# Attention and mixture-of-experts layer: the first batch's attention starts at once, and routing work is spread over three unrolled batches

## Chip, core and metric

The kernel runs on one core of one Trainium2 chip, as one launch. The time is the device time of that launch in microseconds (us). A core has a matrix engine (TensorE, PE in the rows), a vector engine (VectorE, DVE), a scalar engine (ScalarE, ACT), GpSimd (POOL) and a sync engine (SyncE, SP) that issues DMAs; ScalarE and GpSimd issue DMAs too. PE's results go to PSUM, 8 banks of 512 words on each of 128 partitions.

## What is computed

```python
x  = L0_attn_hidden_states            # (8, 256, 256) f32, 2048 rows of 256
xn = _layernorm(x)                    # per row
# attention: 8 batches x 8 pairs of heads (two softmax maps each), head size 128
qkv = xn @ Wqkv_w.T + Wqkv_b
p = softmax(q1 @ k1.T) - lam * softmax(q2 @ k2.T)   # causal, 256 x 256
o = rmsnorm(p @ v) * subln_w * (1 - LAMBDA_INIT)
s = o @ out_w.T + out_b
# feed-forward: 8 experts, each row goes to its two best
logits = xn @ gate_w.T ; top_k(2) ; softmax
out[t] += routes[t, e] * (silu(x @ w_in_gate[e].T) * (x @ w_in_up[e].T)) @ w_out[e].T
result = x + s * silu(out + bias)
```

Every product is made of three f16 matmuls: each operand is held as a high and a low f16 part (high x high, low x high, high x low).

## The kernel before

Each engine has its own instruction stream, written by hand; semaphores order the streams. Nothing is scheduled by a tool: what stands first in the code of an engine is done first on it.

**The start.** SP loads x (four pieces of four 128-row tiles), Wqkv (four pieces, one for each group of heads) and Wo (four pieces). DVE takes mean and variance of all 16 tiles (L1192 to L1198), GpSimd the power -0.5 (L601), DVE normalises (L1170), ACT writes the high halves (L949), DVE the low halves (L1178). PE transposes all rows through PSUM (L744), ACT copies them to SBUF (L958), SP stores those of batches 1 to 7 to DRAM (L414). PE makes the routing logits beside that (`logits`), DVE chooses two experts per row (L1249 to L1266), PE counts rows per expert (L860 to L865), and DVE works out a slot for each row (L1276 to L1301). The weights are split into high (`wq_hi` on ACT, L963) and low parts (`wq_lo` on DVE, L1184; the last quarter on GpSimd, L688 to L691), those of Wo by GpSimd and ACT. Only then does `steps` begin.

**Attention: 32 steps.** A step is one batch b and one group g of two pairs of heads, n = 4b + g: step 0 to 3 are batch 0, steps 4 to 27 are a loop over batches 1 to 6, steps 28 to 33 are written out. Each step holds, in this order on PE: scores of n, projections for n+1 (key, query, value, query: `proj` pieces 0 to 3), weighting of values for n-1, output projection for n-2. DVE's step begins with the low halves of the probabilities (`p_lo`, L1373) and of the outputs (`o_lo`, L1361), then the row maxima (`maxima`, L1342), which I use as the mark of a step. It goes on with the low halves of the projections (`project_lo`, L1230), a slab of expert weights (`gu_lo`, L1441), the value bias (L1243), coefficients (L1381 on), `combine` and `mean_square`; then `beside`, and last `project_lo(b, g, 3)`, for which PE waits before the second half of the next scores. ACT does the high halves (`project_hi`, L999; `value_hi`, L1010), exponentials (L1025), squares (L1052), and `normalise` (L1066). GpSimd does the low half of v (`value_lo`, L648) and a power (`root`, L669). SP issues four DMA transposes a step (L433) and, at g == 2, loads the next batch's transposed x into the one buffer `xT` (L418), after all projections from it.

**Dispatch.** In steps 0 to 3 GpSimd also sends each row to its two slots by indirect DMA (L623, eight in a step) and seven blocks of padding (L637, at most two in a step). The low half of v has one buffer `v32`, so DVE's value bias waits for GpSimd's `value_lo` of the step before. In step 4 ACT writes the first expert weights over the rows' space (`gu_hi`, L1076), after

```python
eng.wait_ge(s_scat_out, 16 * (2 * NT + NPAD))
```

that is, when all 39 scatters have landed. The experts' tiles (39 of them) follow attention, then a last pass writes the output.

## Time and profile before

| | us |
|---|---|
| median of 3 runs (792.05 to 794.67) | 793.98 |
| the profiled execution: its own time | 794.25 |
| its span, first to last instruction | 792.5 |
| PE busy | 645.5 (81%) |
| DVE busy | 526.5 (66%) |
| ACT busy | 457.9 (58%) |
| GpSimd busy | 208.8 (26%) |

The span and the engines' rows come from the profiled execution, whose time is 1.75 us more than its span. PE is the busiest engine, but a share over the whole span mixes three stages: the start, attention, and the experts. In what follows a stage is read by its own rows.

### The profile page before, as it was taken

How to read it: one execution, taken by the hardware profiler on the slowest of the kernel's cores; microseconds unless marked ns; L12 is line 12 of the kernel's file. 1: busy time of each engine (PE TensorE's matmuls, PEld its weight loads, DVE VectorE, ACT ScalarE, POOL GpSimd, SP SyncE). 2: the span in 40 equal slices, each digit the busy share in tenths (PEclk: the TensorE clock that was granted, in tenths of full speed). 3: DMA queues.
4: the chain of work that ended last, by engine and by line, in shares of the span. 5: the costliest groups of instructions: out<-in, count | busy, mean ns of one | idle time of the engine just before them, and what ended most of it. 6: DMA issues, size and time to landing. Idle time of an engine off the chain costs nothing.

```text
span 792.5 us, 17996 instructions
## 1 busy us (share of the span) xinstructions
PE 645.5 (81%) x5461; PEld 508.2 (64%) x5462; DVE 526.5 (66%) x1190; ACT 457.9 (58%) x1344; POOL 208.8 (26%) x196
## 2 busy tenths in 40 slices
PE   0735679499999999999999997464999999999910
PEld 0524567388888888889888886332566666666610
DVE  5896566388888889888898898336344444444426
ACT  2923455588888888988989998234222322322301
POOL 3681777311111211112111111230111111111124
PEclk9877788699999999999999999877999999999975
DMA  9611367357445364563644657776465555555484
GB/s 310 261 28 53 84 138 138 70 77 165 88 110 132 72 166 83 112 137 66 171 80 110 143 93 143 198 174 201 96 122 107 120 119 109 118 119 109 105 286 176
DMA packets 222852, 102.87 MB, mean 130 GB/s; under 512 B 205984, under 2 KB 210336, under 8 KB 222560
## 3 DMA queue, kind: packets, MB, share of 16 engines
q1 hardware_dynamic: 218064, 91.08, 50.6%
q0 software_dynamic: 3744, 10.27, 3.9%
q10 hardware_dynamic: 1008, 1.07, 0.5%
q8 instruction: 19, 0.31, 0.2%
q14 instruction: 17, 0.14, 0.1%
HBM read 37.55 MB, written 16.29 MB: 68 GB/s over the span
## 4 chain that ended last, share of the span: by engine, by line
PE 46%; issue 15%; DVE 14%; ACT 9%; POOL 8%; DMA 6%; SPq 1%; DVEq 0%; POOLq 0%; ACTq 0%
PE PS L721 15%; PE PS L722 15%; PE PS L723 15%; POOL xrow_dram L623 4%; DMA WK<-WK 3%; POOL rm L669 2%; DVE WK L1230 2%; POOL WK L648 1%; ACT WK L1052 1%; ACT WK L1025 1%; ACT WK L1066 1%; DVE mx L1343 1%; ACT WK L999 1%; DMA GU<-in_x 1%; DVE GU L1536 1%
## 5 line engine op out<-in xcount | busy, mean ns | idle before, releaser
L721 PE MATMUL PS<-W,WK 128*128 128x256 f16 (+1 forms) x579 | 161.2, 278 | 35.5 <-DMA WK<-WK 20.9
L722 PE MATMUL PS<-W,WK 128*128 128x256 f16 (+1 forms) x579 | 161.3, 279 | 0.0
L723 PE MATMUL PS<-W,WK 128*128 128x256 f16 (+1 forms) x579 | 161.2, 278 | 0.0
L721 PE MATMUL PS<-WK 128*128 128x128 f16 (+1 forms) x448 | 118.5, 264 | 48.6 <-DVE WK L1230 32.1
L722 PE MATMUL PS<-WK 128*128 128x128 f16 (+1 forms) x448 | 118.7, 265 | 0.0
L723 PE MATMUL PS<-WK 128*128 128x128 f16 (+1 forms) x448 | 118.6, 265 | 0.0
L999 ACT ACTIVATE WK<-PS,qkb 128x256 f16<-128x256 f32 x192 | 82.4, 493 | 53.4 <-PE PS L723 52.8
L721 PE MATMUL PS<-WK,W 128*128 128x256 f16 x384 | 108.4, 282 | 0.8 <-DVE W L1184 0.8
L722 PE MATMUL PS<-WK,W 128*128 128x256 f16 x384 | 108.0, 281 | 0.0
L723 PE MATMUL PS<-WK,W 128*128 128x256 f16 x384 | 107.8, 281 | 0.0
L1025 ACT ACTIVATE WK<-PS,ngm 128x128 f32<-128x128 f32 (+1 forms) x256 | 103.8, 447 | 1.3 <-DVE ngm L1347 1.3
L1230 DVE SCALAR_TENSOR_TENSOR WK<-PS,qkb,WK 128x256 f16<-128x256 f32 x192 | 83.3, 475 | 22.2 <-ACT WK L999 19.0
L1114 ACT ACTIVATE WK<-PS 128x704 f32<-128x704 f32 x39 | 29.5, 756 | 108.5 <-PE PS L723 108.5
L669 POOL TENSOR_TENSOR rm<-ms,half_c 128x4 f32<-128x4 f32 x32 | 38.3, 1196 | 204.4 <-DVE ms L1411 204.4
L1511 DVE SCALAR_TENSOR_TENSOR WK<-PS,WK 128x704 f32<-128x704 f32 x39 | 34.7, 891 | 85.0 <-ACT WK L1114 85.0
L705 POOL DMA_INDIRECT y_dram<-WK x39 | 37.6, 965 | 202.6 <-DVE WK L1503 202.3
L721 PEld LDWEIGHTS PS<-W,WK 128*128 128x128 f16 x579 | 57.7, 100 | 50.2 <-ACT WK L999 17.5
L721 PE MATMUL PS<-GU,WK 128*128 x234 | 85.9, 367 | 3.2 <-DVE WK L1511 3.2
L722 PE MATMUL PS<-GU,WK 128*128 x234 | 86.0, 367 | 0.0
L723 PE MATMUL PS<-GU,WK 128*128 x234 | 85.5, 365 | 0.0
L721 PEld LDWEIGHTS PS<-WK 128*128 128x128 f16 x448 | 44.9, 100 | 56.0 <-issue 37.2
L1066 ACT ACTIVATE WK<-PS,rc 128x256 f16<-128x256 f32 x128 | 53.3, 474 | 25.5 <-DVE rc L1424 25.4
(187 smaller groups left out, 1439.3 us busy)
## 6 DMA issues: line engine op xcount, KB each, us to landing
stage<-in_wgu SPq DMA_DIRECT2D x16, 704.0 KB, 4.3
GU<-in_wqkv SPq DMA_DIRECT2D x4, 1024.0 KB, 14.0
GU<-y_dram SPq DMA_DIRECT2D x8, 512.0 KB, 7.2
WK<-WK SPq DMA_TRANSPOSE x206, 3.0
stage<-in_wd SPq DMA_DIRECT2D x4, 768.0 KB, 5.3
W<-in_wd SPq DMA_DIRECT2D x4, 768.0 KB, 7.6
GU<-in_x SPq DMA_DIRECT2D x4, 512.0 KB, 8.3
s_dram<-WK SPq DMA_DIRECT2D x8, 256.0 KB, 2.3
```

Source lines behind the costliest of these rows:

```text
L623: eng.indirect_dma_start(xrow_dram, bass.IndirectOffsetOnAxis(ap=sli[:, k, t:t + 1].bitcast(U32), axis=0), XROW[:, t, k, :], None).then_in ...
L669: eng.tensor_tensor(rm[:, par, :], ms[:, par, :], half_c[:, 0:4], ALU.pow).then_inc(s_rms, 1)
L705: eng.indirect_dma_start(y_dram, bass.IndirectOffsetOnAxis(ap=xm[:, (j - 2) % 8, 0:1].bitcast(U32), axis=0), yy[:, (j - 2) % 4, :], None). ...
L721: nc.tensor.matmul(o, ah, bh, start=first, stop=False, **kw)
L722: nc.tensor.matmul(o, al_, bh, start=False, stop=False, **kw)
L723: return nc.tensor.matmul(o, ah, bl, start=False, stop=last, **kw)
L999: l = act(dst, bPJ[piece % 2][:, m * S:m * S + S], ACT.Identity, bias=qkb64[:, col:col + 1])
L1025: l = act(ee[:, h, m, c], src, ACT.Exp, bias=ngm[:, par, q, hm:hm + 1], scale=SCALE, accum_out=rs[:, par, m, 2 * h + q:2 * h + q + 1])
L1066: l = act(on[:, h, q * VD:q * VD + VD], bPV[h][:, q * VD:q * VD + VD], ACT.Copy, scale=rc[:, par, 2 * h + q:2 * h + q + 1])
L1114: act(sg[:, j % 2, :], GUP[:, j % 2, 0:FF], ACT.Silu, scale=1.0 / ES).then_inc(s_silu, 1)
L1230: last = v.scalar_tensor_tensor(out=dst, in0=bPJ[piece % 2][:, m * S:m * S + S], scalar=qkb64[:, col:col + 1], in1=hi_, op0=ALU.add, op1=A ...
L1511: v.scalar_tensor_tensor(out=sg[:, par, :], in0=GUP[:, par, FF:GUW], scalar=HS / ES, in1=sg[:, par, :], op0=ALU.mult, op1=ALU.mult).then_i ...
```

## The change

- x comes in pieces of 2, 4, 5 and 5 tiles (`XC`). Only the first two tiles (batch 0) are normalised ahead of attention. SP issues two loads; the 15 others that the start holds are issued by ACT, ahead of its first computation.
- PE's transposes and the store to DRAM are gone. x is transposed by DMA, two transposes a batch (`load_xT`), into one of two buffers `XTB`; those for batch b+1 need no wait for the projections of batch b. 14 more DMA transposes feed the routing logits (`logit_rows`).
- In three unrolled batches (`NB0 = 3`, steps 0 to 11) each engine's step gets pieces of the rest: `ahead(n)` at the start of DVE's step, `beside(n)` near its end, and in ACT's step ahead of the second `normalise`. ACT now normalises tiles 2 to 15 and scales Wo; DVE does all low halves of the weights. The second copy of each row is made by DMA (`copy_rows`).
- GpSimd's scatters move from steps 0 to 3 to steps 7 to 10, the padding to step 11. The wait for all scatters moves from step 4 to step 12, the first of the loop, which now runs over pairs of batches.
- `v32` gets a second buffer.

```diff
         def steps(eng, step):
-            for g in range(NG):
-                step(0, g)
-            with eng.Fori(1, B - 1) as b:
+            for b in range(NB0):
                 for g in range(NG):
-                    step(b, g)
+                    step(b, g, b % 2)
+            with eng.Fori(0, (B - 1 - NB0) // 2) as i:
+                for c in range(2):
+                    for g in range(NG):
+                        step(i * 2 + (NB0 + c), g, (NB0 + c) % 2)
...
+            def load_xT(b, x):
+
+                for tt in range(2):
+                    t = b * 2 + tt
+                    transpose(XTB[:, x, tt, :, :], XROWH[:, t if isinstance(t, int) else ds(t, 1), 0, 0:512] if isinstance(t, int) else
+                              XROWH[:, ds(t, 1), 0, 0:512].rearrange("p a w -> p (a w)"), s_xT_in)
...
-                eng.tensor_tensor(vl[:, up, :, :].rearrange("p t n -> p (t n)"), v32,
+                eng.tensor_tensor(vl[:, up, :, :].rearrange("p t n -> p (t n)"), v32[:, up, :],
...
+                if early and n in (0, 2, 3):
+                    deviation((1, None, 2, 3)[n])
+                if early and n == 6:
+                    pad_rows()
+                if early and 7 <= n < 11:
+                    for t in range(4 * (n - 7), 4 * (n - 7) + 4):
                         dispatch(t)
...
+                if early and n == 11:
+                    for k in range(NPAD):
                         dispatch_pads(k)
...
+                if isinstance(n, int) and n == 2:
+                    logits(0, n)
+                    logits(1, n)
+                if isinstance(n, int) and n in (4, 5):
+                    logits(n - 2, n)
+                if isinstance(n, int) and n == 6:
+                    slot_counts(n)
...
                     if g == 0 and i == 0:
-                        eng.wait_ge(s_wq3lo, DK)
-                        eng.wait_ge(s_scat_out, 16 * (2 * NT + NPAD))
+                        eng.wait_ge(s_wqlo, NG)
+                        if not isinstance(b, int) or b >= NB0:
+                            eng.wait_ge(s_scat_out, 16 * (2 * NT + NPAD))
+                            eng.wait_ge(s_texp_ready, 1)
+                            eng.wait_ge(s_xT_in, b * 32 + 32)
...
+            def beside(n):
+
+                if not isinstance(n, int):
+                    return
+                if n < 2:
+                    wq_hi(n + 2)
+                if n == 1:
+                    norm_rows(1)
+                    rows_hi(1)
+                    wo_hi(0)
+                if n == 2:
+                    for c in range(1, 4):
+                        wo_hi(c)
+                if n in (3, 4):
+                    norm_rows(n - 1)
+                    rows_hi(n - 1)
...
+            def beside(n):
+
+                if not isinstance(n, int):
+                    return
+                if n < 2:
+                    wq_lo(n + 2)
+                if n in (0, 2, 3):
+                    moments({0: 1, 2: 2, 3: 3}[n])
+                if n == 1:
+                    rows_lo(1)
+                    wo_lo(0)
+                if n == 2:
+                    for c in range(1, 4):
+                        wo_lo(c)
+                if n in (3, 4):
+                    rows_lo(n - 1)
...
+                if n == 6:
+                    choose()
+                if n == 7:
+                    slot_rows()
+                if n == 8:
                     pad_slots()
-                if g == 2:
+                if n == 9:
                     tile_experts()
```

Three places in the instruction streams. First ACT's first rows, up to its first computation; before:

```order
L933 DMA sub_s<-in_sub 128x2
L935 ACT_TABLE_LOAD
L935 ACTIVATE gwh<-gw_s 128x16 [waits s_small_in]
L936 ACTIVATE qkb<-qkb_s 128x24
L937 DMA vb_s<-in_vb 128x1024
```

and in the changed kernel (GU holds both Wqkv and x, stage holds Wo):

```order
L949 DMA GU<-in_wqkv 128x2x1024
L940 DMA GU<-in_x 128x4x256
L949 DMA GU<-in_wqkv 128x2x1024 x2
L952 DMA stage<-in_wo 128x1024
L953 DMA stage<-in_wo 128x1024
L940 DMA GU<-in_x 128x5x256 x2
L956 DMA stage<-in_wo 128x1024
L957 DMA GU<-in_wo 128x1024
L958 DMA ob_s<-in_outb 128x256
L959 DMA fb_s<-in_fbias 128x256
L961 ACT_TABLE_LOAD
L961 ACTIVATE gwh<-gw_s 128x16 [waits s_small_in]
```

The bulk loads now stand ahead of ACT's first activation; DVE needs that activation's result (`gwh`) before it normalises.

Second, DVE at the end of step 1, from the last `combine` to the next step's maxima; before:

```order
L1398 SCALAR_TENSOR_TENSOR WK<-WK,al 128x256
L1453 COPY GU<-GU 128x4x512 x2
L1230 SCALAR_TENSOR_TENSOR WK<-PS,qkb,WK 128x256 x2
L1424 TENSOR_TENSOR rc<-rm,am 128x4
L1373 TENSOR_TENSOR WK<-WK 128x384 x2
```

and in the changed kernel (W holds the split weights, GU the raw ones and the rows):

```order
L1465 SCALAR_TENSOR_TENSOR WK<-WK,al 128x256
L1249 SCALAR_TENSOR_TENSOR W<-GU,W 128x2x1024
L1233 TENSOR_TENSOR GU<-GU 128x4x2x128
L1242 SCALAR_TENSOR_TENSOR W<-stage,sub_s,W 128x2x256 x2
L1281 SCALAR_TENSOR_TENSOR WK<-PS,qkb,WK 128x256 x2
L1491 TENSOR_TENSOR rc<-rm,am 128x4
L1440 TENSOR_TENSOR WK<-WK 128x384 x2
```

Two copies leave this place, and a quarter of Wqkv, the low halves of four tiles and a piece of Wo come to it, ahead of the `project_lo` for which PE waits.

Third, GpSimd where the scatters begin and where they end; before, step 0 to 1:

```order
L648 TENSOR_TENSOR WK<-WK 128x512 [waits s_vhi_ready,s_fields,s_slots_ready]
L623 DMA xrow_dram<-GU,sli 4992x258 [waits s_copied]
L629 MEMSET GU 128x1806 [waits s_wqlo]
L637 DMA xrow_dram<-GU,sp 4992x258 [waits s_pad_rows,s_pad_slots] x2
L648 TENSOR_TENSOR WK<-WK 128x512 [waits s_vhi_ready]
L669 TENSOR_TENSOR rm<-ms,half_c 128x4 [waits s_meansq]
```

and in the changed kernel, steps 10 and 11 (of the eight L632 rows ahead one stands):

```order
L632 DMA xrow_dram<-GU,sli 4992x258
L658 TENSOR_TENSOR WK<-WK 128x512 [waits s_pv,s_vhi_ready]
L679 TENSOR_TENSOR rm<-ms,half_c 128x4 [waits s_meansq]
L647 DMA xrow_dram<-GU,sp 4992x258 [waits s_pad_rows,s_pad_slots] x7
L353 UNCONDITIONAL_BRANCH
```

The seven padding scatters, which stood in pairs behind the rows' ones, now stand together behind step 11's power, right ahead of the loop.

## Rows read from the trace of the kernel before

**Rows 1.** Windows: busy us (and instructions) of each engine, clock, DMA share, GB/s.

```profile
core 0: us, PE busy (x) PEld busy (x) DVE busy (x) ACT busy (x) POOL busy (x), PEclk, DMA share, GB/s
0.00:64.40 64.40, 24.08 (x274) 19.75 (x276) 50.04 (x123) 28.55 (x41) 37.04 (x43) 0.83 0.55 199
64.40:134.80 70.40, 50.60 (x426) 42.26 (x425) 45.02 (x118) 37.21 (x133) 41.45 (x40) 0.82 0.41 95
...
161.10:261.60 100.50, 99.06 (x979) 88.37 (x978) 87.58 (x218) 87.88 (x302) 18.47 (x16) 1.00 0.55 111
...
487.10:792.50 305.40, 234.99 (x1473) 147.76 (x1473) 132.00 (x211) 89.28 (x140) 60.60 (x52) 0.89 0.61 145
```

**Rows 2.** Timeline of DVE: the maxima of steps 0, 4, 5, 13, 31.

```profile
64.36 0.69 DVE L1342 TENSOR_REDUCE mx<-PS 128x4 f32<-128x512 f32 x1 [2.76 <-PE PS L805]
...
134.83 0.68 DVE L1342 TENSOR_REDUCE mx<-PS 128x4 f32<-128x512 f32 x1
...
161.12 0.69 DVE L1342 TENSOR_REDUCE mx<-PS 128x4 f32<-128x512 f32 x1 [1.28 <-PE PS L805]
...
261.63 0.68 DVE L1342 TENSOR_REDUCE mx<-PS 128x4 f32<-128x512 f32 x1
...
487.08 0.69 DVE L1342 TENSOR_REDUCE mx<-PS 128x4 f32<-128x512 f32 x1
```

**Rows 3.** Timeline of the start, of several engines (start us, us, what, idle before).

```profile
9.50 0.22 ACT L935 ACTIVATE gwh<-gw_s 128x16 f16<-128x16 f32 x1 [5.03 <-DMA sub_s<-in_sub]
...
13.20 1.54 SPq L410 DMA_DIRECT2D GU<-in_wo  x1
...
37.28 0.87 ACT L999 ACTIVATE WK<-PS,qkb 128x256 f16<-128x256 f32 x2
...
61.75 0.26 PE L721 MATMUL PS<-WK 128*128 128x128 f16 x1 [13.77 <-DVE WK L1230]
```

**Rows 4.** DMA issues by line: count, KB each, median us from issue to landing.

```profile
WK<-WK SPq DMA_TRANSPOSE x206, 3.0
...
stage<-in_wo SPq DMA_DIRECT2D x3, 512.0 KB, 17.5
...
lam_s<-in_lam_in ACTq DMA_DIRECT2D x1, 256.0 KB, 4.8
...
fb_s<-in_fbias ACTq DMA_DIRECT2D x1, 128.0 KB, 10.6
```

**Rows 5.** GpSimd's timeline (three rows), then waits between 60 and 160 us (total, times, longest).

```profile
115.02 1.04 POOL L623 DMA_INDIRECT xrow_dram<-GU,sli  x1 [0.20 <-issue]
...
123.97 0.96 POOL L623 DMA_INDIRECT xrow_dram<-GU,sli  x1 [0.30 <-issue]
...
142.80 0.96 POOL L637 DMA_INDIRECT xrow_dram<-GU,sp  x1 [0.30 <-issue]
...
DVE WK L1243 <- POOL WK L648: 13.4, 3, 6.6
ACT GU L1076 <- DMA xrow_dram<-GU,sp: 12.3, 1, 12.3
```

**Rows 6.** Timeline of one undisturbed step (13), ACT and DVE.

```profile
264.86 0.37 ACT L1025 ACTIVATE WK<-PS,ngm 128x128 f32<-128x128 f32 x1
...
271.19 0.88 DVE L1230 SCALAR_TENSOR_TENSOR WK<-PS,qkb,WK 128x256 f16<-128x256 f32 x2
```

**Rows 7.** Groups of the first 64 us, and one row of DVE's timeline in step 0.

```profile
L963 ACT ACTIVATE W<-GU 128x2048 f16<-128x2048 f32 x4 | 7.4, 1929 | 0.0
...
L1192 DVE BATCH_NORM_STATS2 bn<-GU 128x6 f32<-128x256 f32 x16 | 5.5, 411 | 7.9 <-DMA GU<-in_x 7.9
L1178 DVE TENSOR_TENSOR GU<-GU 128x1024 f16<-128x1024 f32 x4 | 4.8, 1220 | 0.0
L1262 DVE TENSOR_TENSOR GU<-GU 128x128 f32<-128x128 f32 x2 | 2.4, 1209 | 0.1
L1290 DVE TENSOR_TENSOR GU<-GU 128x128 f32<-128x128 f32 x1 | 0.3, 293 | 0.0
...
73.72 2.28 DVE L1184 SCALAR_TENSOR_TENSOR W<-GU,W 128x2048 f16<-128x2048 f32 x1
```

More of the change, by code:

```diff
@@ L228, in build @@
         PS = ctx.enter_context(nc.psum_tensor("PS", [P, 8, 512], F32))
-        PSH = [PS[:, i, :].bitcast(F16) for i in range(8)]
         bPJ = [PS[:, 0, :], PS[:, 1, :]]
@@ L460, in load_wd, with beside @@
                 eng.dma_start(WDRAW[e], wd[e]).then_inc(s_wd_in[e], 16)
-            def beside(b, g):
-                first, last = isinstance(b, int) and b == 0, isinstance(b, int) and b == B - 1
-                if g == 3 and not first:
+            def beside(b, g, x):
+                n = b * NG + g
+                last = isinstance(b, int) and b == B - 1
+                if g == 3 and pos(b):
                     store_s(b - 1)
@@ L489, in beside @@
                     load_gu(b + 1, 0)
-                if g == 3 and not first:
+                if g == 3 and pos(b):
                     eng.wait_ge(s_gu_split, b * 4)
@@ L726, in _ @@
         def _(eng):
-            eng.wait_ge(s_consts, 17)
-            eng.wait_ge(s_gw_ready, 2)
-            def logits(t):
-                b, tt = t // 2, t % 2
-                eng.wait_ge(s_xTev, t + 1)
-                for k in range(DK):
-                    xs = [(xT2[:, b - 1, k, h, :] if b else xT[:, k, h, :])[:, tt * P:tt * P + P] for h in range(2)]
-                    l = three(PS[:, 6, t * NE:t * NE + NE], xs[0], xs[1], gwh[:, k, :], gwl[:, k, :], k == 0, k == DK - 1)
-                l.then_inc(s_lg_ready, 1)
@@ L739, in _ @@
-            for t in range(NT):
-                eng.wait_ge(s_xrow_ready, t // XT + 1)
-                if t >= 4:
-                    eng.wait_ge(s_xTev, t - 3)
-                for q in range(4):
-                    l = nc.tensor.transpose(PSH[2 + t % 4][:, q * P:q * P + P], XROWH[:, t, 0, q * P:q * P + P], ident16[:, :])
-                l.then_inc(s_pt0_ready, 1)
-                if t >= 2:
-                    logits(t - 2)
-            logits(NT - 2)
-            logits(NT - 1)
-            def proj(b, g, piece):
+            eng.wait_ge(s_consts, 12)
@@ new lines, in logits @@
+            def logits(c, n):
+                eng.wait_ge(s_gw_ready, 2)
+                if c:
+                    eng.wait_ge(s_xL_in[c], 16 * (XC[c + 1] - XC[c]))
+                eng.wait_ge(s_v32_ready, n + 2)
+                for i, t in enumerate(range(XC[c], XC[c + 1])):
+                    xs = xL[:, (t - XC[1]) % 9, :, :] if c else XTB[:, 0, t, :, :]
+                    for k in range(DK):
+                        l = three(bPJ[0][:, t * NE:t * NE + NE], xs[:, 2 * k, :], xs[:, 2 * k + 1, :], gwh[:, k, :], gwl[:, k, :], k == 0, k == DK - 1)
+                l.then_inc(s_lg_ready, 1)
@@ new lines, in slot_counts @@
+            def slot_counts(n):
+                eng.wait_ge(s_M_ready, 1)
+                eng.wait_ge(s_v32_ready, n + 2)
+                for sh in range(1, NT):
+                    nc.tensor.matmul(PS[:, 0, sh * NE:P], ones16[:, :], M16[:, 0:P - sh * NE], start=sh == 1, stop=False, skip_group_check=True)
+                nc.tensor.matmul(PS[:, 0, 0:P], sut[:, :], M16, start=False, stop=True, skip_group_check=True)
+                for t in range(NT):
+                    l = nc.tensor.matmul(PS[:, 0, P:P + NE], ones16[:, :], M16[:, t * NE:t * NE + NE], start=t == 0, stop=t == NT - 1)
+                l.then_inc(s_pre_ready, 1)
@@ L754, in proj @@
+            def proj(b, g, x, piece):
                 n = b * NG + g
@@ L943, in _, with norm_rows @@
             act(sm[:, 3:4], sm[:, 1:2], ACT.Exp).then_inc(s_lam_ready, 1)
+            def norm_rows(c):
+                eng.wait_ge(s_nmr_ready, c)
+                for t in range(XC[c], XC[c + 1]):
+                    l = act(X0[:, t, :], X0[:, t, :], ACT.Identity, scale=rstd[:, t:t + 1], bias=nmr[:, t:t + 1])
+                l.then_inc(s_xn_ready, 1)
             def rows_hi(c):
-                t = slice(c * XT, (c + 1) * XT)
+                t = slice(XC[c], XC[c + 1])
                 eng.wait_ge(s_xn_ready, c + 1)
@@ L1083, in step @@
                 gu_hi(b, g)
+                beside(b * NG + g)
                 normalise(b, g, 1)
@@ L1179, in rows_lo, with wo_lo @@
                                 ALU.subtract).then_inc(s_xrow_ready, 1)
+            def wo_lo(c):
+                eng.wait_ge(s_wohi, c + 1)
+                w4, h4, l4 = (w.rearrange("p (a e n) -> p a e n", a=2, e=2) for w in
+                              (WOC[c], *(w[:, 4 * c:4 * c + 4, :].rearrange("p t n -> p (t n)") for w in (woh, wol))))
+                for eb in range(2):
+                    last = v.scalar_tensor_tensor(out=l4[:, :, eb, :], in0=w4[:, :, eb, :], scalar=sub_s[:, eb:eb + 1], in1=h4[:, :, eb, :],
+                                                  op0=ALU.mult, op1=ALU.subtract)
+                last.then_inc(s_wolo, 1)
             def wq_lo(g):
```

448 lines of the change are left out of this document (223 added, 225 removed).

## The prediction, made before the changed kernel was run

> **What bounds the kernel now.** I read the windows first [rows 1]. From 161 to 262 us PE is busy 99.06 of 100.5 us at the full clock: attention, once it runs, is bound by PE. DVE and ACT, at 87.6 and 87.9 us, have an eighth of the time left. In the first 64.4 us PE is busy 24 us, from 64.4 to 134.8 us 50.6 of 70.4. The last 305 us (experts, output) are untouched by the change. So the change can only win or lose in the first 13 steps, and I take the maxima of a step as its mark [rows 2]: step 0 at 64.36, step 4 at 134.83, step 5 at 161.12, step 13 at 261.63, step 31 at 487.08.
>
> From 5 to 13 it takes 100.5 us for 8 steps, 12.56 each, and from 13 to 31 225.45 us for 18, 12.53; as some of these hold short waits, I use 12.45 for an undisturbed step. From 0 to 13 it takes 197.3 us, where 13 undisturbed steps are 161.9: **35.4 us are lost there**, and on top the 64.36 us ahead of step 0. The losses: in steps 0 to 3, (134.83 - 64.36) - 49.8 = 20.7 us, with DVE's value bias waiting 13.4 us for GpSimd's low half of v, which stands behind eight to ten scatters [rows 5]; in step 4, 26.3 - 12.45 = 13.9 us, of which ACT waits 12.3 us for the last padding scatter [rows 5]. The rest, 0.9 us, is small.
>
> The start [rows 3]: ACT evicts the first projection at 37.28 us, and the first scores' second half begins only at 61.75, after PE waited 13.8 us for DVE, which chooses experts and works out slots in between. That is what the change takes out of the way.
>
> **1. The mark of step 0.** DVE must wait for `gwh`. ACT starts it at 9.50 us now [rows 3]. In the changed kernel 12 more loads stand ahead of it. SP's 12 bulk loads of the same size were all issued only when the last was through at 13.20 + 1.54 = 14.7 us [rows 3]; ACT has ten bulk loads (6.3 MB of SP's former 8) and seven small ones. I take 16.5 us (bounds: 12, when nothing holds the queue back; 19). Then: table load and `gwh` 1.5, two tiles normalised 0.7 (taken like the statistics' 0.34 for a tile, [rows 7]), high and low halves of two tiles 0.6 each ([rows 7]: 1.22 us for four), so SP issues the two transposes at about 20.4. DVE goes on with the lambdas, about 3 us, and `wq_lo(0)` 2.28 [rows 7], done at 25.7.
>
> When do the transposes land? In calm traffic 3.0 us after issue [rows 4], that is 24.6: hidden behind `wq_lo`. But the bulk loads are still running: the last of Wo, issued at 13.20, landed with 16 to 17.5 us of delay [rows 4], at 29.5 to 30. Small loads from ACT's queue took 4.8 us at the beginning and 10.6 us in the middle of SP's bulk [rows 4]. The transposes are in that place now, on the other queue. I take the end of the bulk, 31 us, as nearest to the row of 10.6; the other end is 26. The Trainium skill has a rule for it (DMA: Bandwidth & Descriptors, section Queues, rings and completion order): each DMA engine serves its queue rows in turn, packet by packet, and the small rows of a transpose would each wait out a bulk packet. By that rule the first projection starts near 31, without it near 26; the trace's 10.6 against 4.8 us speaks for the rule.
>
> From the first projection to the mark: four projections at the low clock, 2.6 us each (12 wide matmuls; at the full clock a matmul takes 99.06 / 979 = 0.10 us on the average of wide and narrow, twice that at the low one; the clock's mean in this stretch is 0.83 [rows 1], so low in part), one wait for the halves of piece 1, `project_hi` 0.87 and `project_lo` 0.88 [rows 3, 6], then `wq_lo(1)` 2.3: 14.3 us. **Mark 0 at 45 us, 19.4 earlier** (bounds 37 and 49).
>
> **2. Steps 0 to 12.** In an undisturbed step DVE's last `project_lo` starts at 271.19 [rows 6], 9.6 us after the mark, and the next mark follows 2.8 us later; DVE has waited about 1.3 us in the whole step. Everything in `beside` stands right ahead of that `project_lo`, and PE waits for it before the second half of the scores. So what DVE does there is on the path with its full length. What moves there, priced:
> - `wq_lo(2)`, `(3)`: 2 x 2.3 = 4.6 [rows 7].
> - moments of 14 tiles: 0.34 us each (5.5 us for 16 [rows 7]) and 0.1 for the aggregate: 6.5 with chaining.
> - low halves of 14 tiles: 1.22 per four [rows 7]: 4.2.
> - Wo: 8 pieces of 512, by `wq_lo`'s rate 2.3 per 2048: 4.6.
> - choice of experts: 11 steps of 0.32 and two: 3.8. Before, single ones took 1.2 us (L1262) while GpSimd computed beside them; undisturbed ones of that size take 0.29 [rows 7], and GpSimd does none of its large operations any more.
> - counts and slots: about 25 small operations of 0.2 to 0.3: 5.3; pads 1.2; `tile_experts` 2.9; offsets and copies of logits 1.3; a wait of 1 for GpSimd's power in step 0.
>
> Sum on DVE: **35.4 us**. ACT's pieces stand early in its step, ahead of value and projections. Step 1: `wq_hi` 1.9 [rows 7], four tiles normalised 1.7, high halves 1.1, Wo 1.2: 5.9; steps 2 to 4: 3.5 each. ACT has 2 to 3 us before PE needs it (the exponentials start 3.2 us after the mark, 264.86 [rows 6], half of that waiting for PE); what is left is 2.3, 2.1, 2.0 and 2.7: **9.1 us**. It adds to DVE's part and doesn't hide it, since DVE's pieces come behind the exponentials of the same step.
>
> PE: in steps 4 and 5 the logits wait for five transposes that SP issues one after another behind the step's four; they land about 12 us after the mark, where PE wants them at 9.7: with the logits 2 and 3 us. The counts of step 6: 1. **6 us**.
>
> Dispatch: eight scatters take 115.02 to 124.93, 9.9 us [rows 5]; with the low half of v and the power GpSimd's round is 12.6 us against 12.45, and `v32` has a second buffer, so DVE no longer waits: 0. **The wait of 13.4 us is gone.** But step 12: the power of step 11 starts 8.7 us after its mark, the pads 1.4 later, the last of seven 7.6 after that, and it lands 3.15 us after its start (as the one at 142.80 did, [rows 5]): 20.9 us after mark 11. ACT arrives at that wait 11.4 us after mark 11. It stands 9.5 us, and behind it the second `normalise`, value and projections, for which PE waits. By the same ratio as before (13.9 lost for 12.3 waited): **11 us**.
>
> Steps 0 and 1 lack the work of the steps before them: -1.6 us. Sum of the losses: 35.4 + 9.1 + 6 + 11 - 1.6 = **60 us**, against 35.4 before. PE at the low clock costs nothing in this sum; in steps 1 to 3 of before, where the clock's mean was 0.82 [rows 1], the steps were no longer than the waits explain. Mark 13 comes at 45 + 161.9 + 60 = 267, against 261.63: 5.3 later.
>
> **3. The loop.** From 13 to 31 it took 225.45 us [rows 2], 12.53 a step; at 12.45 it would be 224.1. The second x buffer can give back these 1.3 us at most; the two transposes a batch cost SP 2.5 us in a step where it has 5 to spare. The projections read x as two runs of 128 columns, which no row of before prices; I take nothing; if it cost 1% of a matmul, 18 steps would be 2 us longer. -1.3.
>
> **Sum:** +5.3 - 1.3 = +4.0 on the profiled 794.25, which is 0.3 above the median of the runs: 793.98 + 4 = **798 us**. The early start gives 19 us and the waits 16 us, and nearly all of it goes back into steps lengthened by the moved work.
>
> **Rivals.**
> - *The moved work hides.* If DVE's pieces overlap with PE's own work, because PE falls behind at the low clock and has its projections still to do while DVE works, a third to a half of the 44.5 us on DVE and ACT costs nothing: 776 to 784. For it: DVE has idle time in those steps. Against it: PE waits for the last `project_lo`, and in step 0 of before (17.5 us) DVE's 5 us of extras showed in full.
> - *The start is earlier.* The transposes aren't slowed by the bulk: mark 0 at 40, 793.
> - *Slower by a queue.* ACT is held by its own DMA issues to 19 us or beyond, as each issue waits for room in the queue, and the transposes for logits hold up those of the probabilities: mark 0 at 49 and 2 to 3 us more in steps 2, 4, 5: 808 to 812. It decides when `gwh` starts later than 19.
> - *The wait of step 12 is small*, if the scatters land before ACT comes (pads faster than 1.27 us each): 787.
>
> **How the numbers follow.** A difference of 0.3% (2.4 us) is about what a measurement of this kernel can tell from none: faster is below 791.6, slower above 796.4. The forecast (790 to 806): 0.50, of which most is above 796.4. Work hides: 0.25. Earlier start or small wait: 0.12. Slower by a queue: 0.13. Faster 0.35, same 0.18, slower 0.47. The range goes from 781 to 810; outside lie the deeper half of the first rival and the far end of the third. The likeliest one's own range is 790 to 806.
>
> **What would show it.** `gwh` at 16 to 17 us; transposes of batch 0 landing at about 31; marks: step 0 at 45, step 5 at about 140, step 12 near 243, step 13 near 267. ACT waiting 9 to 10 us for the last padding scatter in step 12. Steps 1 to 4 of 17 to 21 us, steps 8, 10 and 11 of 12.5 to 14. The steps from 14 on 12.45. I am wrong if steps 1 to 7 are under 16 us, if mark 0 is before 40, or if the later steps are longer than before.

## The result, and the profile after: 2.5% slower

The changed kernel takes **813.72 us** (median of 4 runs, 813.20 to 814.56), the kernel before 793.83 us (4 runs beside it): ratio 1.0254, 95% interval 1.0231 to 1.0278. The forecast was 798.0 us in a range of 781 to 810; the time lies above the range. The profiled execution has a span of 812.0 us against 792.5, with the same mean clock (0.924 against 0.921).

First the windows of the changed kernel, cut at its own marks (start to mark 0, to mark 5, to mark 13, to mark 31, to the end). They answer to [rows 1].

```profile
core 0: us, PE busy (x) PEld busy (x) DVE busy (x) ACT busy (x) POOL busy (x), PEclk, DMA share, GB/s
0.00:43.12 43.12, 10.90 (x80) 8.16 (x81) 13.06 (x38) 11.69 (x17) 3.87 (x21) 1.00 0.70 232
43.12:137.87 94.75, 66.76 (x612) 56.34 (x613) 69.33 (x173) 66.71 (x201) 16.52 (x13) 0.86 0.36 79
137.87:275.09 137.22, 111.19 (x1040) 95.55 (x1039) 104.60 (x275) 89.03 (x305) 59.48 (x57) 0.90 0.58 131
275.09:507.69 232.60, 224.61 (x2196) 199.58 (x2194) 200.36 (x494) 201.30 (x686) 42.11 (x36) 0.99 0.54 113
507.69:812.00 304.31, 234.78 (x1473) 147.25 (x1473) 131.20 (x211) 88.52 (x139) 60.46 (x52) 0.89 0.60 145
```

Then the marks in DVE's timeline: the maxima of steps 0, 5, 12, 13, 20 and 31, beside those of [rows 2].

```profile
43.12 0.68 DVE L1409 TENSOR_REDUCE mx<-PS 128x4 f32<-128x512 f32 x1
...
137.87 0.69 DVE L1409 TENSOR_REDUCE mx<-PS 128x4 f32<-128x512 f32 x1 [0.92 <-PE PS L813]
...
252.40 0.68 DVE L1409 TENSOR_REDUCE mx<-PS 128x4 f32<-128x512 f32 x1
...
275.09 0.69 DVE L1409 TENSOR_REDUCE mx<-PS 128x4 f32<-128x512 f32 x1 [1.22 <-PE PS L813]
...
367.64 0.69 DVE L1409 TENSOR_REDUCE mx<-PS 128x4 f32<-128x512 f32 x1 [1.00 <-PE PS L813]
...
507.69 0.69 DVE L1409 TENSOR_REDUCE mx<-PS 128x4 f32<-128x512 f32 x1 [0.67 <-PE PS L813]
```

The 19.5 us of the span split by these rows:

| stretch | before | after | difference | forecast |
|---|---|---|---|---|
| to mark 0 | 64.36 | 43.12 | -21.2 | -19.4 |
| mark 0 to 13 | 197.27 | 231.97 | +34.7 | +24.6 |
| mark 13 to 31 | 225.45 | 232.60 | +7.2 | -1.3 |
| mark 31 to the end | 305.4 | 304.3 | -1.1 | 0 |

So the gain of the start is there, and two stretches went wrong: 10 us too many in steps 0 to 12, and 8.5 us in the loop, where I had expected nothing to be lost.

**The start.** These rows are from the timelines of ACT's DMA queue, ACT, SP's queue and PE; they answer to [rows 3].

```profile
6.17 3.88 ACTq L952 DMA_DIRECT2D stage<-in_wo  x1
...
10.59 4.42 ACTq L940 DMA_DIRECT2D GU<-in_x  x2
15.03 4.45 ACTq L956 DMA_DIRECT2D stage<-in_wo  x1
...
22.26 0.21 ACT L961 ACTIVATE gwh<-gw_s 128x16 f16<-128x16 f32 x1
...
24.83 1.32 SPq L419 DMA_TRANSPOSE XTB<-GU  x1
...
30.46 0.37 PE L727 MATMUL PS<-XTB,W 128*128 128x256 f16 x1 [30.46 <-DMA XTB<-GU]
```

ACT issues seventeen DMAs ahead of its first computation (the section on the change counts fifteen). Two single issues (3.88 and 4.45 us) and one pair (4.42) hold it long, until `gwh` comes at 22.3 us instead of 9.50 [rows 3]; DVE waited 12.6 us for it.

**Steps 0 to 12.** Four idle times of PE in steps 2, 4, 5 and 6 (logits and counts), and the one of ACT in step 12. "issue" means a wait for which the profile shows no releaser; these instructions wait for transposes and for scatters.

```profile
95.17 0.17 PE L727 MATMUL PS<-gwh,GU 128*128 128x8 f16 x1 [5.55 <-issue]
...
133.24 0.17 PE L727 MATMUL PS<-gwh,GU 128*128 128x8 f16 x1 [2.98 <-issue]
...
151.34 0.17 PE L727 MATMUL PS<-gwh,GU 128*128 128x8 f16 x1 [3.27 <-issue]
...
169.81 1.00 PE L752 MATMUL PS<-GU,ones 128*128 128x120 f16 x15 [3.50 <-DVE GU L1326]
...
260.56 0.79 ACT L1101 ACTIVATE GU<-stage 128x704 f32 x1 [9.07 <-issue]
```

And a pattern that the kernel before has in its first 64 us [rows 7]: in steps 8 to 11 each subtraction of GpSimd (L658, the low half of v) meets one stretched instruction of DVE. Timelines of GpSimd and DVE, steps 8, 10 and 11:

```profile
202.28 1.72 DVE L1451 SCALAR_TENSOR_TENSOR al<-rs,sm,ri 128x4 f32<-128x4 f32 x1
202.80 1.17 POOL L658 TENSOR_TENSOR WK<-WK 128x512 f16<-128x512 f32 x1
...
230.03 2.24 DVE L1508 SCALAR_TENSOR_TENSOR GU<-stage,GU 128x704 f16<-128x704 f32 x1
230.35 1.17 POOL L658 TENSOR_TENSOR WK<-WK 128x512 f16<-128x512 f32 x1
...
245.60 1.79 DVE L1451 SCALAR_TENSOR_TENSOR al<-rs,sm,ri 128x4 f32<-128x4 f32 x1
246.20 1.16 POOL L658 TENSOR_TENSOR WK<-WK 128x512 f16<-128x512 f32 x1
```

L1451 takes 0.22 us and L1508 0.88 us in undisturbed steps. Step 9 shows the same (1.79 at 216.23). Together 1.50 + 1.57 + 1.36 + 1.57 = 6.0 us. Steps 4 and 5 have it in small: the pair of L1440, 1.03 us elsewhere, takes 1.87 and 1.52 beside L658.

**The loop.** Steps of 12.2 to 13 us, but the one from 350.73 to 367.64 is 16.9 us long. In it PE stands still for 2.8 us up to 363.36 and DVE for 2.5 us up to 364.82, with no releaser shown. The DMA view of the window 270 to 430 us names the queues that load instructions; in the kernel before the same window has no such queue.

```profile
363.36 0.23 PE L727 MATMUL PS<-WK 128*128 128x128 f16 x1 [2.84 <-issue]
364.82 1.03 DVE L1440 TENSOR_TENSOR WK<-WK 128x384 f16<-128x384 f32 x2 [2.48 <-issue]
...
q8 instruction: 15, 0.25, 0.7%
q14 instruction: 15, 0.12, 0.2%
```

This step is the return of the changed loop, from its second batch (8 steps in the body) to its first.

### The profile page after: what moved, and what is told of

Its sections match the earlier page's. It is cut to its first block, busy times and chain, and to the rows that moved or that the text cites. A ratio compares the mean times of both kernels' runs of the same rounds, so it can differ in the third digit from the quotient of the medians.

```text
span 812.0 us, 17579 instructions
## 1 busy us (share of the span) xinstructions
PE 648.2 (80%) x5397; PEld 506.9 (62%) x5398; DVE 518.6 (64%) x1188; ACT 457.3 (56%) x1347; POOL 182.4 (22%) x177
## 4 chain that ended last, share of the span: by engine, by line
PE 45%; issue 17%; ACT 10%; DVE 9%; POOL 8%; DMA 6%; ACTq 3%; SPq 1%; POOLq 0%; DVEq 0%
PE PS L727 14%; PE PS L728 14%; PE PS L729 14%; DMA WK<-WK 5%; POOL xrow_dram L632 4%; POOL rm L679 2%; ACT WK L1047 2%; ACT WK L1074 2%; POOL WK L658 2%; ACT WK L1088 1%; ACT WK L1021 1%; DVE WK L1281 1%; DVE GU L1629 1%; DMA GU<-y_dram 1%; ACT GU L1101 1%
## 5 line engine op out<-in xcount | busy, mean ns | idle before, releaser
L727 PE MATMUL PS<-WK 128*128 128x128 f16 (+1 forms) x448 | 121.8, 272 | 39.5 <-DVE WK L1281 23.9
L727 PE MATMUL PS<-W,WK 128*128 128x256 f16 (+1 forms) x451 | 125.2, 278 | 26.4 <-DMA WK<-WK 26.4
L727 PE MATMUL PS<-XTB,W 128*128 128x256 f16 x384 | 108.1, 281 | 31.6 <-DMA XTB<-GU 30.5
L729 PE MATMUL PS<-W,WK 128*128 128x256 f16 (+1 forms) x451 | 125.3, 278 | 0.0
L728 PE MATMUL PS<-W,WK 128*128 128x256 f16 (+1 forms) x451 | 125.2, 278 | 0.0
L729 PE MATMUL PS<-WK 128*128 128x128 f16 (+1 forms) x448 | 122.0, 272 | 0.0
L728 PE MATMUL PS<-WK 128*128 128x128 f16 (+1 forms) x448 | 122.0, 272 | 0.0
L728 PE MATMUL PS<-XTB,W 128*128 128x256 f16 x384 | 107.6, 280 | 0.0
L729 PE MATMUL PS<-XTB,W 128*128 128x256 f16 x384 | 107.5, 280 | 0.0
L658 POOL TENSOR_TENSOR WK<-WK 128x512 f16<-128x512 f32 x32 | 37.9, 1185 | 156.9 <-ACT WK L1032 156.8
## 6 DMA issues: line engine op xcount, KB each, us to landing
GU<-in_wqkv ACTq DMA_DIRECT2D x3, 1024.0 KB, 12.2
```

Source lines behind the costliest of these rows:

```text
L658: eng.tensor_tensor(vl[:, up, :, :].rearrange("p t n -> p (t n)"), v32[:, up, :], vh[:, up, :, :].rearrange("p t n -> p (t n)"), ALU.subtr ...
L727: nc.tensor.matmul(o, ah, bh, start=first, stop=False, **kw)
L728: nc.tensor.matmul(o, al_, bh, start=False, stop=False, **kw)
L729: return nc.tensor.matmul(o, ah, bl, start=False, stop=last, **kw)
```

## The experiments

The theory after this reading: (A) the loop costs time because its body has two batches; (B) the wait of step 12 and the start held by ACT's issues are full losses; (C) the rest of steps 0 to 12 is PE's waits for the logits' transposes and DVE's instructions held by GpSimd. The rival to all: PE, DVE and ACT together have this much to do in these steps, so a wait that is taken away comes back elsewhere. The median of before was 793.35 us beside e1 to e4, 792.99 beside e5 to e8, and 793.62 beside e9 to e12. Savings are given against 813.72. They are good to 1 to 3 us only: in e2, e3, e6 and e7, which don't touch the start, mark 0 stands at 42.0 to 42.3 us instead of 43.1, and of e3's saving 2.7 us lie ahead of step 12, where it changes nothing. Where a price matters, take the one that the edited steps show.

**e1: the kernel before, with the changed kernel's kind of loop.** Nothing else of the change is in it.

```diff
-            with eng.Fori(1, B - 1) as b:
-                for g in range(NG):
-                    step(b, g)
+            with eng.Fori(0, (B - 2) // 2) as i:
+                for c in range(2):
+                    for g in range(NG):
+                        step(i * 2 + (1 + c), g)
```

> The kernel before, with one thing changed: its loop runs over pairs of batches (8 steps in the body, three passes) in place of single batches (4 steps, six passes). Theory A (the body of 8 steps no longer stays in the engines' instruction memory, and each pass back to its start has to wait for instructions): two returns of about 4.4 us each, as the one return of the changed kernel showed (16.9 us for a step in place of 12.5), and a few tenths in other steps: 9 to 12 us slower than before, so 803 to 806, with instruction transfers all through the loop. Rival B (the loop's 7 us came with the DMA transposes of x and its second buffer, not with the loop): no change, 793 to 795.

Measured 806.52 us (805.59 to 808.77), ratio 1.0177 (1.0148 to 1.0206). Two of its steps, 11 and 19, are 16.7 and 17.9 us long, the others from step 5 on 12.2 to 13.5: the two returns of this loop. Of the second, ACT and DVE, again without a releaser, and the instruction queues from 270 to 430 us:

```profile
352.35 0.52 ACT L1038 ACTIVATE WK<-WK 128x384 f16<-128x384 f32 x1 [2.41 <-issue]
...
356.91 1.03 DVE L1374 TENSOR_TENSOR WK<-WK 128x384 f16<-128x384 f32 x2 [2.33 <-issue]
...
q8 instruction: 14, 0.23, 0.6%
q14 instruction: 13, 0.11, 0.2%
```

The body's size alone costs 13 us here, 4.2 and 5.4 of it in the two returns; the rest is spread. (A) holds.

**e2: the changed kernel, with a loop over single batches** and, in it, one x buffer instead of two.

```diff
-            with eng.Fori(0, (B - 1 - NB0) // 2) as i:
-                for c in range(2):
-                    for g in range(NG):
-                        step(i * 2 + (NB0 + c), g, (NB0 + c) % 2)
+            with eng.Fori(NB0, B - 1) as b:
+                for g in range(NG):
+                    step(b, g, 1)
...
```

> The changed kernel, with its loop over single batches again (batches 3 to 6, one x buffer inside the loop, so that the transposes for the next batch wait for the projections of this one). Theory A (size of the loop's body): steps 13 to 31 come back from 232.6 us to about 225 to 227, the step of 16.9 us is gone: 806 to 808 in all. Rival B (DMA transposes of x in the loop cost the time): the steps stay as long, and with one buffer the third step of each batch gets 1 to 3 us longer: 814 to 822.

Measured 811.03 us (809.54 to 811.64), ratio 1.0227, 3 us short of what (A) expected. The step of 16.9 is gone and the instruction queues fall to 3 and 2 loads between 270 and 430 us, all of them ahead of 325 us; the eight-step body of the changed kernel has some in every stretch of 25 to 40 us. But once a batch a step takes 13.2 to 13.4 us where it took 12.5, as the x transposes now wait for the batch's last projection. From mark 13 to 31 it is 229.0 against 232.6 us: the second buffer was worth its place, only its price, the double body, was higher.

**e3: ACT's wait for the scatters not in step 12, but a batch later.**

```diff
+                        if x == 0 and not isinstance(b, int):
+                            eng.wait_ge(s_scat_out, 16 * (2 * NT + NPAD))
                         if not isinstance(b, int) or b >= NB0:
-                            eng.wait_ge(s_scat_out, 16 * (2 * NT + NPAD))
                             eng.wait_ge(s_texp_ready, 1)
...
```

> The changed kernel, with ACT's wait for all scatters moved from batch 3 (step 12) to batch 4 (step 16); the weights written in batch 3 lie over the space of x, not of the rows that are scattered. Theory: step 12 falls from 22.7 to 12.5 to 13 us and nothing takes its place, 9 to 10 us faster than the changed kernel: 803 to 805. Rival: step 12 is held by something else behind ACT's wait (the transposes and scatters that share the DMA engines), then less than 4 us come back: 810 and more.

Measured 802.17 us (801.38 to 804.12), ratio 1.0119: 11.5 us less. Step 12 takes 13.8 us instead of 22.7, and nothing replaces the wait. The reason for it to stand in step 12 was not there: the expert's weights written in that batch don't overlap the rows that are scattered.

**e4: ACT's ten bulk loads given to SP, behind the two transposes of batch 0.**

```diff
             eng.wait_ge(s_xrow_ready, 1)
             load_xT(0, 0)
+            for g in range(1, NG):
+                ...
+            eng.dma_start(WOC[3], wo[:, 3072:4096]).then_inc(s_wo_in[3], 16)
...
```

> The changed kernel, with the ten bulk loads that ACT issues ahead of its first activation given back to SP, which issues them behind the two transposes of batch 0. Theory (ACT's own issues hold its first activation back to 22.3 us): that activation starts at 9 to 11 us, the mark of step 0 comes at about 30 in place of 43.1, and 10 to 13 us come back: 801 to 804. Rival (the start is bound by the loads themselves, and the later loads then miss their places in steps 0 to 3): mark 0 is earlier, but marks 2 to 5 are not: 810 to 814.

Measured 799.58 us (797.95 to 802.77), ratio 1.0092: 14.1 us less. Timelines of ACT, SP's queue and PE:

```profile
8.70 0.22 ACT L961 ACTIVATE gwh<-gw_s 128x16 f16<-128x16 f32 x1 [2.79 <-DMA sub_s<-in_sub]
...
11.51 2.63 SPq L419 DMA_TRANSPOSE XTB<-GU  x2
...
16.53 0.37 PE L742 MATMUL PS<-XTB,W 128*128 128x256 f16 x1 [16.53 <-DVE W L1249]
```

`gwh` is ready 13.6 us earlier, PE begins at 16.5 instead of 30.5 us, and mark 0 comes at 28.37. Steps 0 to 12 take as long as they did (231.0 us). So the bulk loads may be issued 10 us later; they were only in the way.

**e5: e2, e3 and e4 together**, with ACT's wait for the scatters in step 15 and not 16, as the loop's body has one batch.

> The changed kernel with three edits at once: the loop over single batches with one x buffer, ACT's ten bulk loads given to SP behind batch 0's transposes, and ACT's wait for the scatters put off to step 15. Alone they gave 2.7, 14.1 and 11.5 us. If the three lie in different stretches and don't share a cause, they add: 813.7 - 28.3 = 785.4 us (783 to 788), mark 0 at 28, step 12 of 14 us, no step of 16 to 18 behind mark 13. Rival: the earlier start brings the weights' halves up against loads that now land later, or the scatters' wait comes back as another one in step 15: 790 to 797, no better than the kernel before the change.

Measured 787.31 us (784.27 to 788.81), ratio 0.992 (0.9891 to 0.995): 26.4 us less than the changed kernel where the sum says 28.3. Within the noise they add. This is faster than the kernel before.

**e6: the logits read what is there, not their own transposes.** The 14 transposes stay, and SP and GpSimd wait for them before they reuse the space. The logits of all tiles then come from the wrong rows of x, so the routing and the output are wrong; the run is for the time only.

```diff
-                if c:
-                    eng.wait_ge(s_xL_in[c], 16 * (XC[c + 1] - XC[c]))
...
-                    xs = xL[:, (t - XC[1]) % 9, :, :] if c else XTB[:, 0, t, :, :]
+                    xs = XTB[:, n // NG, t % 2, :, :]
```

> The changed kernel, but the logits of all tiles are taken from the x buffer of the projections, so PE doesn't wait for the 14 transposes issued for them (which stay). The logits and the routing are then other ones, made from tiles 0 and 1. In the changed kernel PE waits 5.6, 3.0 and 3.3 us ahead of the logits in steps 2, 4 and 5. If these waits are on the path with their full length, steps 2, 4 and 5 are 11 to 12 us shorter together: 802 us. If the waits mostly cover work that DVE and ACT have to do in the same steps anyway, 3 to 5 us: 809 to 811.

Measured 804.80 us (801.89 to 807.29), ratio 1.0146: 8.9 us less, between the two. From mark 0 to 13 it takes 223.8 instead of 232.0 us; beside e2, steps 2, 4 and 5 are 1.6, 4.2 and 3.1 us shorter, step 3 is 1.2 longer. Of 11.8 us of waits some 8 were on the path; the forecast had 5, for steps 4 and 5 alone.

**e7: GpSimd's eight scatters of a round split around the low half of v.**

```diff
                 value_lo(b, g)
+                if early and 8 <= n < 12:
+                    for t in range(4 * (n - 8) + 2, 4 * (n - 8) + 4):
+                        dispatch(t)
...
-                    for t in range(4 * (n - 7), 4 * (n - 7) + 4):
+                    for t in range(4 * (n - 7), 4 * (n - 7) + 2):
                         dispatch(t)
```

> The changed kernel with GpSimd's eight scatters of a round split: four, then the low half of v of the next step, then the other four. In the changed kernel the low half of v comes behind all eight, 7 to 8 us after the step's mark, and beside it one instruction of DVE is stretched: 2.24 us for the low half of an expert's weights in step 10 (0.88 elsewhere) and 1.79 us for a coefficient in step 11 (0.22 elsewhere). Theory: GpSimd's subtraction of 512 columns holds DVE up when DVE works in SBUF; moved to where DVE reads PSUM, these 1.2 to 1.6 us per step in steps 8 to 11 go: 4 to 6 us, 808 to 810, steps 10 and 11 at 12.4 to 12.8. Rival: the scatters themselves or their DMAs slow DVE, or DVE is held wherever GpSimd works: within 1.5 us of the changed kernel.

Measured 808.67 us (808.26 to 809.24), ratio 1.0185: 5.1 us less. Steps 8 to 11 take 55.5 instead of 58.4 us, and step 12, where the last of the pads' scatters starts 18.0 instead of 19.0 us after mark 11, 0.8 less; the other 1.4 us of the difference lie in steps that the edit doesn't touch. DVE and GpSimd in step 11 of this kernel:

```profile
236.06 1.52 DVE L1417 SCALAR_TENSOR_TENSOR ngm<-mx,lc 128x8 f32<-128x8 f32 x1
...
236.38 1.16 POOL L658 TENSOR_TENSOR WK<-WK 128x512 f16<-128x512 f32 x1
```

The subtraction moved, and the stretched instruction is now the one that DVE has there: L1417 takes 1.52 us instead of 0.20, in two of the four steps, and 0.51 in a third. In step 8, where DVE works on L1284 and L1431 with an input in PSUM, nothing is stretched. Two of about 1.3 us and one of 0.3 remain of 6.0, and 2.9 us were saved in these steps: the sum closes. What holds DVE is the subtraction, not the scatters, which surround every instruction in both kernels.

**e8: e5 and e7 together.**

> The three edits of e5 and the split scatters of e7 in one kernel. If the fourth adds as it does alone: e5 less 4 to 6 us, 780 us (777 to 784). Rival: without the wait of step 12 GpSimd's round is no longer what the steps wait for, and the fourth edit adds under 1.5 us.

Measured 782.97 us (781.65 to 785.32), ratio 0.9871 (0.9828 to 0.9913): 4.3 us less than e5, of which the traces show 2.3 in steps 8 to 11.

**e9: e8, with the low halves of Wo back on GpSimd** (DVE's `wo_lo` of steps 1 and 2 gone; GpSimd multiplies and subtracts as in the kernel before).

> e8 with the low halves of Wo given back to GpSimd (one chunk in step 1, three in step 2; each two multiplications of 512 columns and one subtraction of 1024, some 4.3 us in the kernel before the change). Eight operations of 0.6 us leave DVE in steps 1 and 2. If DVE's pieces lie on the path with their full length, as the prediction has it, and GpSimd works beside DVE at no cost: 4.6 us less than e8, 778.4 us, step 1 at 17.9 and step 2 at 18.6. If GpSimd's operations stretch DVE's by as much as they take off it (single instructions of DVE took 1.2 instead of 0.3 us beside GpSimd before the change): 782 to 784, no gain.

Measured 783.69 us (783.38 to 784.00), ratio 0.9867: no gain. Step 1 is 1.6 us shorter, step 2 1.0 longer. This doesn't show that Wo's pieces cost nothing on DVE. In step 2 DVE is rid of six of the eight, 4.1 us, and is yet busy 19.7 us instead of 16.3 (e8, the first row under e10): beside GpSimd's work on Wo, DVE's instructions with both inputs in SBUF are held as in steps 8 to 11. The window of step 2 and two rows of DVE's timeline:

```profile
62.22:85.24 23.02, 17.30 (x166) 14.72 (x165) 19.73 (x41) 16.65 (x49) 17.28 (x13) 0.81 0.51 100
...
71.81 3.54 DVE L1484 SCALAR_TENSOR_TENSOR WK<-WK,al 128x128 f32<-128x128 f32 x2
...
80.77 3.76 DVE L1459 TENSOR_TENSOR WK<-WK 128x384 f16<-128x384 f32 x2
```

The same pairs take 0.74 and 1.02 us in e8. So what left DVE came back to it.

**e10: e8, with DVE's extra pieces of steps 0 to 4 ahead of the coefficients.**

```diff
                 value_bias(b, g)
+                early = isinstance(b, int) and b * NG + g < 5
+                if early:
+                    beside(b * NG + g)
                 coefficients(b, g)
...
-                beside(b * NG + g)
+                if not early:
+                    beside(b * NG + g)
                 project_lo(b, g, 3)
```

> e8 with DVE's extra pieces of steps 0 to 4 put ahead of the coefficients instead of behind them, so that they run while ACT does its own extra pieces and the exponentials. The prediction says that ACT's pieces (9.1 us in steps 1 to 4) add to DVE's, because DVE's come behind the exponentials of the same step. If so, DVE works in the time in which it waited for ACT: 7 to 9 us less than e8, 774 to 776. If DVE's pieces now hold up the probabilities' transposes, and with them PE, as much: 781 to 785.

Measured 783.69 us (781.02 to 786.02), ratio 0.9877: no gain between the medians either. Windows of step 2, first e8, then e10:

```profile
64.30:86.30 22.00, 15.62 (x160) 13.55 (x159) 16.33 (x45) 15.47 (x47) 3.93 (x3) 0.83 0.53 112
```

```profile
62.50:84.60 22.10, 16.94 (x161) 14.25 (x159) 16.34 (x46) 16.64 (x50) 3.46 (x3) 0.81 0.56 114
```

The step is as long, and PE needs 1.3 us more for as many matmuls. PE still waits 4.9 us for the logits' transposes in it (5.4 in e8). From mark 0 to 5 the trace of e10 is 1.6 us shorter than that of e8: PE waits 4.4 us less for DVE's `project_lo` (15.5 against 19.9), and is busy 2.5 us longer (69.1 against 66.6) for as many matmuls.

**e11: e8, with the logits of steps 2 and 4 computed in steps 3 and 5.**

```diff
-                if isinstance(n, int) and n == 2:
+                if isinstance(n, int) and n == 3:
                     logits(0, n)
                     logits(1, n)
-                if isinstance(n, int) and n in (4, 5):
-                    logits(n - 2, n)
+                if isinstance(n, int) and n == 5:
+                    logits(2, n)
+                    logits(3, n)
...
```

The buffer for the transposed rows has 11 places instead of 9.

> e8 with the logits of the first two groups of tiles computed in step 3 instead of 2, and those of the third in step 5 instead of 4, so that their transposes have a step's time; the buffer for them has 11 places instead of 9. PE waited 5.6 and 3.0 us for these transposes in the changed kernel. With the waits gone steps 2 and 4 lose what they lost in e6 (1.6 and 4.1 us, of which 1.3 came back in step 3): 4 to 5 us less than e8, 778 to 779. If the transposes now stand ahead of the probabilities' ones in the next step and hold those up: 781 to 784.

Measured 779.71 us (778.46 to 781.84), ratio 0.9811 (0.9788 to 0.9835). Steps 2 and 4 are 1.7 and 5.3 us shorter, and 3, 5 and 6 together 2.6 longer: 4.4 us net in the trace, 3.3 between the medians of e8 and this one.

**e12: e9, e10 and e11 together.**

> e9, e10 and e11 in one kernel. If all three add: 783 - 4.6 - 8 - 4.5 = 766 us. If GpSimd's work on Wo costs DVE what it saves, and only the other two add: 770 to 771. If the three recover the same idle time of PE, so that the best of them is all there is: 774 to 776.

Measured 778.12 us (776.60 to 779.73), ratio 0.979 (0.9769 to 0.9811), the fastest of all. Mark 0 to 5 takes 85.0 us, against 95.2 in e8 and 89.7 in e11: beside e11, the edits of e9 and e10 do shorten the early steps, more than the 0.8 and 1.6 us of each alone on e8. Which of the two needs the later logits for that, no run shows. But marks 5 to 13 take 130.0 us, against 124.4 in e8 and 126.5 in e11. Two waits of PE stand in the steps that grew most, 5 and 11, for transposes of the logits and of the probabilities:

```profile
129.91 0.17 PE L760 MATMUL PS<-gwh,GU 128*128 128x8 f16 x1 [2.84 <-issue]
...
221.32 0.28 PE L760 MATMUL PS<-WK 128*128 128x256 f16 x1 [3.25 <-DMA WK<-WK]
```

Of the 17 us expected 5 came.

## Why the prediction was wrong, by its own steps

**Wrong: part 3, the loop.** "I take nothing" was the working of it, and the stretch missed by 8.5 us. I counted only what stands in a step, and a longer loop body changes nothing there. What the rows show: the four-step body of before loads no instructions from 270 to 430 us, the eight-step body loads them all the time and stops PE, DVE and ACT at its return. e1 shows the cost of the longer body without any other part of the change, and in e2 the long step is gone. That the stops are waits for these loads is read from the queues; no row names a releaser. The prediction had named this sign itself: wrong "if the later steps are longer than before". I should have asked of the change what it does to the size of the loop's body; the trace of before had the answer in what its DMA view lacks there. The Trainium skill (Runtime: NRT & Kernel Launch, section Instruction fetch mechanics) says that instructions are prefetched in order, and that a taken branch to a place outside the two blocks that are held waits for a DMA load of it. By that rule the return of a long body costs a wait each time and that of a short one none; 16.9, 16.7 and 17.9 us steps against 12.2 to 13.4 agree. This was the rule that spoke against the change.

**Wrong: the sum of steps 0 to 12,** 70 us of losses measured (231.97 - 161.9) where I had 60. By terms:
- *"PE: 6 us"*. The logits took 8 instead of 5 (e6; step 2 wasn't in the sum at all), and in step 6 PE waits 3.5 us for DVE's choice of experts and counts for 1.0, where I had 1: some 6 us missed. That part of the 3.5 on the path wasn't tried by itself.
- *"GpSimd's round is 12.6 us against 12.45, so DVE no longer waits: 0. The wait of 13.4 us is gone."* The wait is gone, and a cost of the same instruction came in its place: held behind eight scatters, GpSimd's subtraction runs while DVE works in SBUF, 6.0 us in steps 8 to 11, shown by e7. I had the sign of it in [rows 7], 1.2 us for single choices beside GpSimd and 0.3 alone, and used it only to say that choices get cheaper. The Trainium skill (SBUF — State Buffer, section SBUF: two separate sides) says that DVE and GpSimd share a pair of ports under an exclusive lock, which DVE also needs for two inputs from SBUF while GpSimd reads SBUF. The rows agree on which are held: L1451, L1508 and L1417, and in e9 L1484 and L1459 beside other work of GpSimd, but not L1284 and L1431 with an input in PSUM. In the rows of steps 8 to 11 DVE's instruction is recorded 0.3 to 0.6 us ahead of the subtraction, so they don't show which of the two took the ports first.
- *"Step 12: it stands 9.5 us; 11 us."* It stood 9.07 us, and e3 puts its cost at 8.9 us of step 12. Right in place, 2 us too high.
- *"DVE: 35.4 us, with its full length; ACT: 9.1."* The durations were right (`wq_lo` 2.28, choices 0.29, statistics 4.8 us for 14 tiles), except Wo's, 5.5 us for its 8 pieces instead of 4.6. ACT's 9.1 doesn't follow from its own figures: 5.9 and three times 3.5, less 2 to 3 in each step, leave 4.4 to 8.4. What lay in PE's way are its waits from mark 0 to 13 of the changed kernel (total, times, longest):

```profile
PE PS L727 <- DVE WK L1281: 34.9, 12, 8.5
PE PS L727 <- issue: 12.6, 4, 5.5
...
PE PS L752 <- DVE GU L1326: 3.5, 1, 3.5
```

  Of the 34.9 us for `project_lo` 8.5 stand in step 12, behind ACT's wait for the scatters. 26.4 are left, where I had 44.5 for DVE and ACT. No run takes these pieces away: e9 gave their time back as held instructions, and e10, which lets DVE work beside ACT, cut PE's waits by 4.4 us. How the 26.4 split between DVE and ACT stays open.
- *"PE at the low clock costs nothing in this sum."* The reason given was that steps 1 to 3 of before were no longer than their waits explain, and in the 13 steps of before PE was indeed busy only 164.3 us. Here it isn't so. From mark 0 to 13 PE is busy 66.76 + 111.19 = 178.0 us, 16.1 more than the 161.9 of 13 undisturbed steps, and idle 54.0; the two are the 70 us. By an estimate from the rows of steps 2 and 6, the matmuls for logits and counts are some 4 of the 16. The rest goes with a granted clock of 0.80 to 0.92 in steps 0 to 8 and 0.77 in step 12, so in part 1.2 GHz, against 1.00 in steps 9 to 11. What a full clock would have given back, no run shows.

So the sum of 60 came as near as it did by errors that point both ways: 18 us too much for the pieces, 16 left out for PE's own time, and too little for logits and held instructions.

**Right in size, not in its way: part 1.** Mark 0 at 43.1 against 45 (37 to 49). The bound on `gwh` failed, 22.3 against 12 to 19: ACT's seventeen issues (thirteen more than before ahead of `gwh`, not twelve) took 20.1 us, the long ones, as I read them, waiting for room in the queue. By the threshold that I gave, the rival "slower by a queue" decides; its total, 808 to 812, is the nearest to the 813.7. What it adds in time was not what it said, though: mark 0 wasn't at 49, and in steps 2, 4 and 5 the logits' transposes held up PE's logits, not the probabilities. The transposes, issued at 24.8 when little bulk was left, landed at 30.5 and not as late after issue as assumed, and from the first projection to the mark it took 12.7 us and not 14.3. Two errors cancelled. e4 shows the price: 14 us lost at the start, more than any other single step.

**The rest.** The end, where nothing changes, takes 304.3 against 305.4 us. Steps 1 to 4 took 18.5, 22.7, 16.8 and 20.4 us, where 17 to 21 were forecast, and steps 8, 10 and 11 15.5, 13.5 and 13.7, where 12.5 to 14 were.

The rival "the moved work hides" was wrong in its time: no step from 1 to 7 was under 16.8 us. In its term it came closer than the forecast. 18 of the 44.5 us, between the third and the half that it named, don't show as waits of PE. But the work at the low clock, behind which it let them vanish, is part of the 16 us that the sum had at nothing.

Where the gain went, then: the changed kernel lost 14 us to ACT's own issues, 9 to a wait that could stand a batch later, 8 to the logits' transposes, 6 to DVE held by GpSimd, some 7 to its loop (232.60 against 225.45 us). With the first two, the loop and half of the fourth mended (e8) the same change is 1.3% faster than before, with later logits and the rest (e12) 2.1%.

## What to carry to other kernels

Before unrolling more steps into a loop, look whether the short loop loads instructions at all; if it doesn't, the longer body has to earn its loads and one stop at each return. Bulk loads issued by an engine that computes hold that engine; give them to a queue with nothing behind them, after the small transfers on which the first matmul hangs. A wait before a buffer is overwritten belongs to the first writer that really overlaps it, and costs of two engines in one step are added only if one waits for the other. Work that goes from DVE to GpSimd is a gain only where DVE has no instruction with both inputs in SBUF beside it.

## What the runs showed of the hardware that was not expected

- Returns of an eight-step loop body (steps of 16.7, 16.9 and 17.9 us) against steps of 12.2 to 13.4 us; 15 and 15 instruction loads in 160 us against none for the four-step body of before. In e2, with four steps in the body and more code ahead of it, 3 and 2.
- On ACT's queue in the changed kernel the first nine issues took 0.5 to 0.7 us each, and behind them two single ones 3.9 and 4.5 us and a pair 4.4; on SP's queue in e4 a pair took 3.6 us and a single one 4.5, and SP had no transpose to issue until 43.2 us.
- GpSimd's 1.17 us subtraction adds 1.3 to 1.6 us to one DVE instruction with both inputs in SBUF that stands right ahead of it, even one of 0.22 us, less to one that begins later (0.3 in e7's step 10), and nothing to those that read PSUM; indirect DMAs issued by GpSimd beside DVE show no such mark. Its longer work on Wo made pairs of 0.74 and 1.02 us take 3.54 and 3.76 (e9).
